# Cross-attention and ternary feed-forward layer: another order of all five engine programs

## What was changed

All five programs (SyncE's loads and transpositions, GpSimd, ScalarE, TensorE, VectorE) call the same functions with the same arguments, in another order. No function, operand, buffer or wait is edited. In the loop, VectorE takes `q_norm` between the two `maxes`, `k_norm` after the first reciprocal, and `t_scale`, `ln_first` and `residual` ahead of the second reciprocal; `t_compare` moves behind it. TensorE turns the queries ahead of `attend(i, 0)`. ScalarE's context copy and ternary conversion go from the middle to the front of the pass. GpSimd's `ctx_low` goes to the front and `ctx_scaled` ahead of the norms. In the head, SyncE issues the second query and key slices ahead of Wv and Wo, TensorE takes keys and queries ahead of the turns of Wv and the Wv Wo products, and VectorE moves the low parts `ww_lo` back. The tail is interleaved anew on all engines; there `up`, `down`, `gather`, `hidden` and the finishing calls change places. Its hunks are left out below, with those of the head on TensorE and ScalarE, which are of the same kind.

```diff
--- before.py
+++ after.py
@@ -417,29 +417,29 @@
             load_ctx(0)
             load_ctx(1)
             load_q(0)
+            load_q(1)
+            load_k(1)
             load_wv(0)
-            load_wo(0)
-            load_k(1)
             load_k(2)
             load_wv(1)
-            load_q(1)
+            load_wo(0)
+            load_k(3)
             load_q(2)
-            load_k(3)
             load_x(1)
+            load_q(3)
+            load_k(5)
             load_wo(1)
-            load_q(3)
+            load_k(4)
             load_q(4)
-            load_q(5)
-            load_k(5)
-            load_k(4)
             turn_p(0, 0)
...
@@ -591,95 +591,95 @@
             split_k_lo(0)
             ln_rstd(1, 0)
             split_q_lo(0)
-            key_norms(0)
             split_k_hi(1)
             split_k_lo(1)
+            key_norms(0)
             query_norms(0)
+            split_k_hi(2)
+            key_norms(1)
+            split_k_hi(3)
+            query_norms(1)
             split_q_hi(2)
-            split_k_hi(2)
-            split_k_hi(3)
-            key_norms(1)
             split_q_lo(2)
-            query_norms(1)
-            ctx_scaled(0)
...
             for i in range(HEAD, TAIL):
+                if i in CTX_AT:
+                    ctx_low(CTX_AT[i])
                 norm_p(i + 1)
                 split_p_hi(i + 1)
                 if i - 1 in T_AT:
                     ternary(T_AT[i - 1])
+                if i + 1 in CTX_AT:
+                    ctx_scaled(CTX_AT[i + 1])
                 query_norms(i + 3)
                 key_norms(i + 3)
                 if i in W1_AT:
                     w1_home(W1_AT.index(i))
-                if i + 1 in CTX_AT:
-                    ctx_scaled(CTX_AT[i + 1])
-                if i in CTX_AT:
-                    ctx_low(CTX_AT[i])
                 if i in LN_AT:
                     ln_rstd(LN_AT[i][1], LN_AT[i][0])
+            norm_p(28)
+            w2_home(0)
+            split_p_hi(28)
+            key_norms(30)
...
             for i in range(HEAD, TAIL):
+                if i in CTX_AT:
+                    ctx_copy(CTX_AT[i])
+                if i + 3 in T_AT:
+                    ternary(T_AT[i + 3])
                 exps(i + 1, 0)
                 exps(i + 1, 1)
                 o_hi(i, 0)
                 q_hi(i + 2)
                 k_hi(i + 2)
                 p_hi(i + 1)
-                if i in CTX_AT:
-                    ctx_copy(CTX_AT[i])
-                if i + 3 in T_AT:
-                    ternary(T_AT[i + 3])
                 square_q(i + 3)
                 o_hi(i, 1)
                 if i + 1 in X_AT:
                     x_hi(X_AT[i + 1])
                 square_k(i + 3)
             exps(28, 0)
-            square_q(30)
...
@@ -1286,84 +1286,84 @@
                 scores(i + 1, 1)
                 project(i - 1, 0)
                 project(i - 1, 1)
+                turn_q(i + 2)
                 attend(i, 0)
-                turn_q(i + 2)
                 turn_k(i + 2)
                 queries(i + 3)
                 attend(i, 1)
+                keys(i + 3)
                 if i + 1 in X_AT:
...
@@ -1583,226 +1583,226 @@
             ctx_lo(0, bS[0][:, 0:KT * P])
             ln_norm(0, 1)
             ctx_lo(1, bS[1][:, :])
+            x_lo(1)
             ctx_lo(2, bS[0][:, KT * P:2 * KT * P])
-            x_lo(1)
             gains()
             ctx_bound()
             k_norm(0)
-            ww_lo(0)
-            ww_lo(1)
+            split_q_first(1)
             q_norm(0)
-            split_q_first(1)
+            split_k_lo(2)
             k_lo(0)
-            split_k_lo(2)
             q_lo(0)
             split_k_lo(3)
-            ww_lo(2)
             k_norm(1)
             maxes(0, 0)
+            ww_lo(0)
+            q_norm(1)
             ln_first(1, 2)
-            ww_lo(3)
-            q_norm(1)
+            ww_lo(1)
+            ln_second(1, 2)
             recip(0, 0)
             maxes(0, 1)
             split_q_lo(3)
             k_lo(1)
-            ln_second(1, 2)
+            q_lo(1)
+            k_norm(2)
...
             for i in range(HEAD, TAIL):
-                if i in T_AT:
-                    t_scale(T_AT[i])
+                if i - 2 in LN_AT:
+                    ln_norm(*LN_AT[i - 2])
                 if i in X_AT:
                     x_lo(X_AT[i])
                 maxes(i + 1, 0)
+                q_norm(i + 2)
                 maxes(i + 1, 1)
-                q_norm(i + 2)
+                recip(i + 1, 0)
                 k_norm(i + 2)
-                recip(i + 1, 0)
+                if i in T_AT:
+                    t_scale(T_AT[i])
+                if i in LN_AT:
+                    ln_first(*LN_AT[i])
+                if i % PAIRS == 0 and i >= PAIRS:
+                    residual(i // PAIRS - 1)
+                recip(i + 1, 1)
                 if i - 1 in T_AT:
                     t_compare(T_AT[i - 1])
-                if i in LN_AT:
-                    ln_first(*LN_AT[i])
-                if i - 2 in LN_AT:
-                    ln_norm(*LN_AT[i - 2])
-                recip(i + 1, 1)
                 o_lo(i, 0)
                 rescale(i + 1)
                 q_lo(i + 2)
                 k_lo(i + 2)
                 p_lo(i + 1)
                 split_p_lo(i + 1)
-                if i % PAIRS == 0 and i >= PAIRS:
-                    residual(i // PAIRS - 1)
                 if i in LN_AT:
...
```

More of the change, by code:

```diff
@@ L611, in _ @@
             key_norms(3)
-            split_k_hi(5)
[L613 to L617, removed]
+            ctx_low(0)
+            split_q_hi(4)
+            ln_rstd(2, 1)
+            norm_p(1)
+            query_norms(3)
+            split_p_hi(1)
+            split_k_hi(5)
+            key_norms(4)
             split_q_hi(5)
-            key_norms(4)
-            ln_rstd(2, 1)
             split_k_hi(6)
@@ L827, in _ @@
             split_q_hi(0)
+            ctx_hi(1, bS[1][:, :])
+            x_hi(1)
             table()
-            ctx_hi(1, bS[1][:, :])
             ctx_hi(2, bS[0][:, KT * P:2 * KT * P])
-            x_hi(1)
             square_k(0)
+            square_q(0)
             wv_copy(0)
             wv_copy(1)
-            square_q(0)
-            ww_hi(0)
-            ww_hi(1)
+            wv_copy(2)
             square_k(1)
+            wv_copy(3)
             k_hi(0)
             q_hi(0)
-            wv_copy(2)
-            ww_hi(2)
-            wv_copy(3)
             square_q(1)
-            ww_hi(3)
+            ww_hi(0)
+            square_k(2)
+            ww_hi(1)
             ctx_spread()
             exps(0, 0)
-            square_k(2)
             k_hi(1)
+            q_hi(1)
             exps(0, 1)
-            ww_hi(4)
-            q_hi(1)
+            ww_hi(2)
             square_q(2)
+            ww_hi(3)
             p_hi(0)
             square_k(3)
+            ww_hi(4)
             ctx_copy(0)
+            exps(1, 1)
             ww_hi(5)
-            exps(1, 1)
+            k_hi(2)
+            exps(1, 0)
+            square_q(3)
+            ww_hi(6)
             q_hi(2)
[L860 to L863, removed]
+            p_hi(1)
             ww_hi(7)
@@ L872, in _ @@
             square_q(4)
+            q_hi(3)
+            exps(2, 1)
+            o_hi(1, 0)
             p_hi(2)
-            exps(2, 1)
             square_k(5)
-            o_hi(1, 0)
+            q_hi(4)
             k_hi(4)
-            q_hi(4)
             exps(3, 0)
-            square_q(5)
             o_hi(1, 1)
             exps(3, 1)
+            square_q(5)
             p_hi(3)
@@ L885, in _ @@
             o_hi(2, 0)
-            square_k(6)
+            ternary(1)
             exps(4, 0)
@@ L890, in _ @@
             exps(4, 1)
+            o_hi(3, 0)
             k_hi(5)
-            o_hi(3, 0)
             p_hi(4)
             square_q(6)
-            ternary(1)
             o_hi(3, 1)
             x_hi(2)
+            square_k(6)
             for i in range(HEAD, TAIL):
+                if i in CTX_AT:
+                    ctx_copy(CTX_AT[i])
+                if i + 3 in T_AT:
+                    ternary(T_AT[i + 3])
                 exps(i + 1, 0)
@@ L920, in _ @@
             square_k(30)
-            o_hi(27, 1)
+            square_q(30)
             p_hi(28)
-            square_q(31)
             x_hi(6)
             exps(29, 0)
-            q_hi(30)
+            o_hi(27, 1)
             square_k(31)
             k_hi(30)
+            q_hi(30)
             p_hi(29)
+            square_q(31)
+            o_hi(28, 0)
             exps(29, 1)
-            o_hi(28, 0)
+            o_hi(28, 1)
+            relu(0)
+            exps(30, 0)
+            k_hi(31)
             q_hi(31)
-            k_hi(31)
-            o_hi(28, 1)
-            exps(30, 0)
             exps(30, 1)
+            o_hi(29, 0)
             p_hi(30)
-            relu(0)
             relu(1)
-            o_hi(29, 0)
+            hidden(0)
             exps(31, 0)
```

(232 more changed lines are left out.)

94 lines of the change are left out of this document (44 added, 50 removed).

## The program it belongs to

```python
x = x + xattn(layernorm(x), ctx)
    # q = h @ Wq, k = ctx @ Wk, v = ctx @ Wv, by head; q and k are RMS-normalised and scaled by gq and gk
    # out = softmax(q k^T / sqrt(D)) v, all heads joined, @ Wo
x = x + ffn(layernorm(x))
    # w1, w2 = ternary(W_fc), ternary(W_proj)  (groups of 64, scale = mean |w|)
    # h = relu(x @ w1^T)^2; hn = h * rsqrt(mean(h^2) + eps); hn @ w2^T
```

## The kernel as it stood

| | before |
|---|---|
| median of 3 runs | 321.89 us (319.56 to 472.18) |
| profiled execution, its own time | 321.65 us |
| its span | 319.9 us |
| PE busy | 294.6 us, 92% |
| DVE (VectorE) busy | 291.2 us, 91% |
| ACT (ScalarE) busy | 246.6 us, 77% |
| POOL (GpSimd) busy | 231.1 us, 72% |
| chain that ended last | DVE 54%, issue 14%, DMA 12%, PE 9%, POOL 7% |

### Its profile

The page is one execution under the profiler, slowest core; times in us unless marked ns, Lnnn a source line. Parts: engine busy times, 40 slices in busy tenths (PEclk is TensorE's granted clock), DMA queues, the critical chain, the costliest instruction groups (busy, mean ns, idle before and its releaser), DMA issues.

```text
span 319.9 us, 7752 instructions
## 1 busy us (share of the span) xinstructions
PE 294.6 (92%) x2311; PEld 269.4 (84%) x2311; DVE 291.2 (91%) x655; ACT 246.6 (77%) x1021; POOL 231.1 (72%) x355
## 2 busy tenths in 40 slices
PE   6899889799999899999999999999998999999994
PEld 5789779789989799888888898888888998879894
DVE  3699889899999999999999999999999799889794
ACT  2889878688978788787788897887777797876670
POOL 3587687566888767888888678888888584556372
PEclk9999999999999999999999999999999999999999
DMA  6992764373333334334343733443436515330012
GB/s 187 321 305 75 171 161 101 66 199 67 69 66 68 67 68 68 67 69 68 66 70 66 125 74 68 67 70 66 68 67 91 111 34 96 70 66 3 0 37 98
DMA packets 82282, 29.35 MB, mean 92 GB/s; under 512 B 72512, under 2 KB 81728, under 8 KB 82240
## 3 DMA queue, kind: packets, MB, share of 16 engines
q1 hardware_dynamic: 81952, 28.85, 42.3%
q10 hardware_dynamic: 288, 0.00, 0.0%
HBM read 9.96 MB, written 1.05 MB: 34 GB/s over the span
## 4 chain that ended last, share of the span: by engine, by line
DVE 54%; issue 14%; DMA 12%; PE 9%; POOL 7%; SPq 1%; ACT 1%; POOLq 0%; DVEq 0%
DVE Pq L1466 11%; DMA T<-Pq 7%; DVE nb L1445 7%; DVE Ol L1407 5%; DVE ql L1407 4%; DVE kl L1439 4%; DVE Pq L1456 4%; DVE qn L1423 3%; DMA Wor<-in_L_xattn_Wo 3%; DVE kn L1430 3%; POOL Pq L511 2%; DMA Wqr<-in_L_xattn_Wq 2%; DVE wneg L1508 2%; DVE wpos L1507 2%; DVE xn L1402 2%
## 5 line engine op out<-in xcount | busy, mean ns | idle before, releaser
L752 ACT ACTIVATE Pr<-bS,nb 128x256 f32<-128x256 f32 x128 | 59.3, 477 | 36.2 <-DVE nb L1445 35.0
L502 POOL TENSOR_SCALAR Pr<-Pr,rs 128x256 f32<-128x256 f32 x64 | 37.5, 586 | 25.3 <-DVE rs L1452 19.9
L1466 DVE SCALAR_TENSOR_TENSOR Pq<-Pr,rs,Pq 128x256 f16<-128x256 f32 x64 | 39.7, 660 | 3.7 <-POOL Pq L511 3.7
L983 PE MATMUL bO<-T,ch 128*128 128x256 f16 x128 | 35.4, 277 | 8.0 <-DMA T<-Pq 5.7
L1445 DVE TENSOR_REDUCE nb<-bS 128x2 f32<-128x512 f32 x64 | 41.6, 680 | 0.2 <-PE bS L985 0.2
L511 POOL TENSOR_SCALAR Pq<-Pr,rs 128x256 f16<-128x256 f32 x64 | 32.1, 502 | 13.2 <-DMA T<-Pq 6.5
L983 PE MATMUL bY<-WWh,Oh 128*128 128x256 f32 x128 | 37.2, 290 | 2.0 <-DVE xt L1513 2.0
L983 PE MATMUL bS<-kh,qh 128*128 128x256 f32 x128 | 37.1, 290 | 0.0
L984 PE MATMUL bS<-kl,qh 128*128 128x256 f32 x128 | 36.1, 282 | 0.0
L984 PE MATMUL bY<-WWl,Oh 128*128 128x256 f32 x128 | 36.1, 282 | 0.0
L985 PE MATMUL bS<-kh,ql 128*128 128x256 f32 x128 | 36.1, 282 | 0.0
(11 more groups left out here) (195 smaller groups left out, 1125.8 us busy)
## 6 DMA issues: line engine op xcount, KB each, us to landing
Wqr<-in_L_xattn_Wq SPq DMA_DIRECT2D x8, 256.0 KB, 4.9
Wor<-in_L_xattn_Wo SPq DMA_DIRECT2D x2, 1024.0 KB, 9.1
Wkr<-in_L_xattn_Wk SPq DMA_DIRECT2D x8, 128.0 KB, 3.1
Wvr<-in_L_xattn_Wv SPq DMA_DIRECT2D x2, 512.0 KB, 7.2
T<-Pq SPq DMA_TRANSPOSE x64, 3.1
WvT<-in_L_ffn_W_fc SPq DMA_DIRECT2D x1, 1024.0 KB, 5.4
Wor<-in_L_ffn_W_proj SPq DMA_DIRECT2D x1, 1024.0 KB, 4.9
out<-xn SPq DMA_DIRECT2D x4, 256.0 KB, 2.2
```

Of the source, the lines that this page charges most:

```text
L502: last = gp.tensor_scalar(Pr[0][:, t, :], Pr[0][:, t, :], rs[0][:, t:t + 1], UNIT, ALU.mult, ALU.mult)
L752: last = act.activation(Pr[u][:, t, :], bS[u][:, t * SKV:(t + 1) * SKV], ACT.Exp, bias=nb[u][:, t:t + 1], scale=1.0, accum_out=su[u][:, t: ...
L983: pe.matmul(dst, sth, mvh, start=start, stop=False, **kw)
L1466: last = dve.scalar_tensor_tensor(planes(1, 1)[:, t], tiles_p(1)[:, t], rs4[:, t:t + 1], planes(1, 0)[:, t], ALU.mult, ALU.subtract)
```

## Measured

Run time went down by 3.3%.

| | before | after |
|---|---|---|
| median | 322.5 us (4 runs) | 310.94 us (310.48 to 311.67, 4 runs) |
| ratio after to before | | 0.9673, 95% interval 0.9601 to 0.9745 |
| span of the profiled execution | 319.9 us | 309.5 us |
| PE busy | 294.6 us, 92% | 294.4 us, 95% |
| DVE busy | 291.2 us, 91% | 285.0 us, 92% |

The change made the kernel 3.3% faster. The medians are of all runs, the ratios and intervals of fast runs alone, so that of the four runs before, one of 472.18 us does not enter the ratio. TensorE's busy time is the same, so it idles less; VectorE has 6.2 us less busy time for the same 655 instructions.

What follows compares the result with a forecast made beforehand. The prediction took VectorE to set the pace in the loop's ternary steps, with PE the limit after the change. From 321.9 us it took 7.5 us for the loop and 1 us for head and tail: 313.4 us, range 308.5 to 319.5.

Steps and rivals of the forecast that it cites:

- Contention as what paced the loop: In the loop's ternary steps: split_p_lo takes 1.64 us beside GpSimd's product, 0.79 us without; 0.85 us taken for contention.
- What of it the new order takes away: In a ternary step: all 0.85 us goes, VectorE needs 7.27 us, PE limits at 7.54 in place of 8.12 us.
- The step of the argument that failed: In the loop: GpSimd's plane writing and most products are over when the subtractions start, moved back about 1.1 us.
- The count of steps: In the loop: about 16 ternary steps gain up to 9.3 us, of which 7.5 us is counted.
- TensorE's earlier turn of the queries: In the loop: normalising the queries earlier takes away most of PE's 0.40 us wait ahead of their turn.
- Head and tail at 1 us: Head and tail: keys and queries ahead of the Wv Wo work give about 1 us net, with a large uncertainty.
- The forecast's slow case: New loop waits of 0.4 us a step and a head losing 4 us as Wo comes late: about 325 us.

## Review

### Why the prediction was right, and where it was not

The kernel went from 322.5 to 310.94 us in the medians, and without one run of 472.18 us before, the ratio is 0.967; the forecast was 313.4 us in a range of 308.5 to 319.5, faster with a chance of 0.64. The direction and the mechanism in the loop were right. The split of the gain was not: it put 7.5 us in the loop and 1 us in head and tail together, where the traces show 4.0 us in the loop, 4.15 us in the head and 2.5 us in the tail. Two misses went in opposite directions, so that the sum came within 2.5 us of the measured time is in good part luck.

**The main cause** of the measured outcome has three parts. In the loop (4.0 us), VectorE's subtractions of two on-chip operands (`p_lo` and, behind it, the pair `split_p_lo`) meet less of GpSimd's products for the ternary weights: with the new order of VectorE's loop alone, a ternary step falls from 8.12 to 7.73 us and the kernel is 0.9% faster (ratio 0.9906, 0.9871 to 0.9942), and with all five new loops 1.2% (0.9877, 0.9814 to 0.9940). In the head (4.15 us), the new order of the loads together with the new orders of the engines gives 1.7% (0.9828, 0.9768 to 0.9889) and a start of step 4's low parts 4.1 us earlier in the changed kernel. The tail gives the rest, 2.5 us.

**Contention as what paced the loop: right.** The forecast read the 1.64 us of the pair of subtractions, against 0.79 us where GpSimd had no product, as contention. Where the products were moved away from the pair, it took 0.88 us in the same kind of step (that kernel was 8.3% slower, since VectorE waited 3.14 us in the step for the late products). Where the products were cut to 64 elements a partition, with all waits kept, 13 regular steps fell from 105.48 to 99.32 us in the old order and from 101.99 to 98.75 us in the new one. The two orders are then 0.57 us apart in place of 3.49 us: the new order's gain in the loop is mostly contention that it avoids. The 13 steps average 7.64 and 7.60 us then, near the 7.54 us that the forecast gave as TensorE's limit. Its price was a little off: the 0.79 us of a pair without a product was counted from the end of `p_lo`, the 1.64 us from the pair's own start. By one measure, from start to next start, the pair loses 0.77 us (1.56 against 0.79), and `p_lo` loses 0.20 us (0.79 against 0.59), which the forecast left out. The pair without a product, before:

```profile
72.12 0.87 DVE L1466 SCALAR_TENSOR_TENSOR Pq<-Pr,rs,Pq 128x256 f16<-128x256 f32 x2
72.91 0.24 DVE L1393 BATCH_NORM_AGGREGATE mv<-stats 128x2 f32<-128x6 f32 x2
```

**What of it the new order takes away: too large.** The forecast took all 0.85 us of the pair away, had VectorE at 7.27 us, made TensorE the limit at 7.54 us, and kept 7.5 of the 9.3 us that 16 steps would give. The step is 7.73 us, VectorE is still busy 19.79 of 20.00 us, and the 13 steps still lose 101.99 - 98.75 = 3.2 us to the products. The step of the argument that failed is that most of the products should be over when the subtractions start, because GpSimd's chain hangs on VectorE's first reciprocal and keeps its place while the subtractions move back. GpSimd's plane writing waits for the second reciprocal, and the new order puts `k_norm` and `t_scale` between the two: the second reciprocal comes 1.37 us after the first in place of 0.73 (143.56 - 142.19, against 149.85 - 149.12). Counted from the first reciprocal, `p_lo` starts 3.77 us later in place of 2.45, but the first product also starts 3.09 us later in place of 2.86, and `split_p_lo` at 4.36 us meets the second product, which runs until 4.92 us. The wait for the second reciprocal is not all of it: before, the second product ended 4.60 us after the first reciprocal (153.72 - 149.12), so even a chain that had not moved would have reached into the pair. (`t_compare`, which the forecast counted among the work put ahead of the subtractions, stood there before as well; `k_norm` and `t_scale` are what came.) From the differences between starts on VectorE, `p_lo` gives back 0.20 us (0.79 to 0.59) and `split_p_lo` 0.40 us (1.56 to 1.16); taking turns between maxima, norms and reciprocals costs some 0.2 us again, which leaves 0.39 us.

**The count of steps: too high.** Sixteen steps at 0.39 us would still be 6.2 us, and the loop gained 4.0. Only 11 of the 16 ternary steps had the pair at 1.64 us before; in the other five it took 1.23 us already, as in all 16 after, so the new order had nothing to win on the pair there. Eleven steps at 0.39 us, an estimate from these rows, are 4.3 us.

**TensorE's earlier turn of the queries: in the loop no term.** The forecast named a wait of 0.40 us ahead of it. VectorE's loop alone reached the same 7.73 us without that edit. In that run TensorE waited 4.5 us in all for transpositions between 135 and 235 us, with all five new loops 0.4 us, and the step was 7.73 us in both: what TensorE waits for does not set the pace here.

**Head and tail at 1 us: much too small.** The forecast had no row of the head to size this term. The head's gain was 4.15 us: from step 0 to step 4, each counted from the start of its `p_lo`, TensorE was busy 28.28 of 32.75 us before and 27.86 of 28.60 us after, so 3.7 us of idle time went. In the 29 us from 31 to 60 us it was busy 25.13 us before and 28.26 us after:

```profile
31.00:60.00 29.00, 25.13 (x197) 22.72 (x195) 25.78 (x55) 22.75 (x97) 21.93 (x35) 1.00 0.57 129
```
```profile
31.00:60.00 29.00, 28.26 (x227) 26.11 (x226) 28.99 (x66) 25.33 (x102) 22.31 (x37) 1.00 0.69 147
```

One such idle time before had this origin: GpSimd's plane writing of step 1 waited 1.95 us for a transposition, the query norms of step 3 stood behind it, and TensorE waited 1.17 us for the queries scaled by them. It is no cause that can be taken out by itself: with these GpSimd calls put in the new order alone, the kernel was 1.1% slower (1.0076 to 1.0140), since VectorE then waited 3.58 us for the plane writing, whose place had moved on GpSimd's list and not on VectorE's. Nor are the loads: with the new order of the loads alone it was 1.8% slower, with the new heads of the compute engines and the old loads 1.4% slower (part of it may be the granted TensorE clock, 0.983 or 0.984 in four of its six runs), with both 1.7% faster. The gain is an interaction. The forecast's slow case, a head that loses 4 us because Wo comes late, is seen in the run with the new loads alone, where TensorE waited 2.88 and 2.49 us for Wo; in the changed kernel it does not happen: the folded product of Wv and Wo was moved behind the first keys, queries and scores as well, starts at 18.94 us in place of 13.34, and waits for no load.

**The tail** was not tried by itself, so which of its moves counts stays open. All runs that kept the old tail need 41.6 to 41.7 us from step 31 to the end, both that have the new one 39.19 us, whatever their head and loop. TensorE's busy time in it falls from 36.58 to 35.14 us, as more of its work stands ahead of step 31, and its idle time from 5.1 to 4.1 us.

### What to carry to other kernels

Where two engines slow each other, draw both lists against the event that each really waits for, not against a common one: here GpSimd's plane writing waited for the second reciprocal, which moved with the work put ahead of it, and 3.2 of the 6.2 us that 13 steps lost to the contention stayed. Count the steps that show the loss, too, not those that could: 11 had it in full, and not 16. A product cut to a small piece, with its waits left in place, measures the whole cost of such a contention and tells how much of it an order can still win; moving the product measures a new wait as well. And an order is one design over all engines: in the head each half of it alone made the kernel slower, by 1.4% and 1.8%, and both together made it faster by 1.7%.

### What the runs showed that was not expected

GpSimd pays for the contention too, and it moves when VectorE's list moves. Before, VectorE's two comparisons for the ternary weights (`t_compare`) ran beside GpSimd's scaling (`norm_p`), whose pair took 1.39 us, and the pair of its plane writing (`split_p_hi`) took 1.04; after, the comparisons run beside `split_p_hi`, and it is `norm_p` at 1.04 and `split_p_hi` at 1.39 us. The comparisons took 0.40 to 0.42 us in both.
